# Attention over a paged cache: the new keys' probabilities of two heads transposed by one matmul

### What does this kernel compute?

```python
k_all = jnp.concatenate([kc, k], axis=1)      # 512 cached + 32 new keys
v_all = jnp.concatenate([vc, v], axis=1)
scores = jnp.einsum('bqhd,bkhd->bhqk', q, k_all) * SCALE
scores = jnp.where(valid[:, None, None, :], scores, -1e+30)
probs = jax.nn.softmax(scores, axis=-1)
o = jnp.einsum('bhqk,bkhd->bqhd', probs, v_all)
return jnp.einsum('bse,de->bsd', o.reshape(bsz, seqlen, HQ * D), Wo)
```

### What was edited?

The transposes of the cached keys stay one step at a time. The new keys' probabilities of an even step and the following odd one lie side by side and are transposed by one instruction, in the odd step, into 64 rows of PSUM. ScalarE copies both halves out in the odd step. The buffers of the new keys' transposed probabilities are four, one for each step modulo 4, in place of two times four; the rows of the sequence before are set to zero by ScalarE when a new sequence first uses a buffer. The closing matmuls with the new values become `weigh_new`: in an even step i those of steps i - 2 and i - 1. The probabilities have four buffers (two pairs) in place of three.

```diff
-    sm = sb("sm", [P, 3, KEYS + S])
+    sm = sb("sm", [P, 2, 2 * (KEYS + S)])
+    keys_at = lambda i: (0, KEYS + 2 * S)[i % 2]
+    new_at = lambda i: KEYS + S * (i % 2)
...
-    ptn = sb("ptn", [P, 2, TB, P])
+    ptn = sb("ptn", [P, 4, P])
...
         def turn_probs(i):
             pe.wait_ge(scaled, i + 1)
-            if i:
-                pe.wait_ge(pt_ready, i)
-            else:
+            if i >= 2:
+                pe.wait_ge(pt_ready, i - 1)
+            if i == 0:
                 pe.wait_ge(v_ready, NU - NR)
             for c in range(KC):
-                pe.transpose(pT[i % 2][:, P * c:P * (c + 1)], sm[:, i % 3, P * c:P * (c + 1)], m.ident[:])
-            pe.transpose(pN, sm[:, i % 3, KEYS:], m.ident[:]).then_inc(p_turned, 1)
+                last = pe.transpose(pT[i % 2][:, P * c:P * (c + 1)], sm_keys(i)[:, P * c:P * (c + 1)], m.ident[:])
+            if i % 2:
+                if i >= 3:
+                    pe.wait_ge(ptn_ready, i // 2)
+                last = pe.transpose(pN, sm[:, i // 2 % 2, KEYS:KEYS + 2 * S], m.ident[:])
+            last.then_inc(p_turned, 1)
...
             for c in range(KC):
-                pe.matmul(out, vg[:, b % 2, c, D * g:D * (g + 1)], pt[:, j, P * c:P * (c + 1)],
-                          start=(c == 0), stop=False)
-            pe.matmul(out, vn[:, b // TB, D * g:D * (g + 1)], ptn[:, j, b % TB], start=False,
+                last = pe.matmul(out_of(i), vg[:, b % 2, c, D * g:D * (g + 1)], pt[:, i % 2, P * c:P * (c + 1)],
+                                 start=(c == 0), stop=False)
+            last.then_inc(weighed, 1)
+
+        def weigh_new(i):
+            b, g = divmod(i, HK)
+            pe.wait_ge(ptn_ready, i // 2 + 1)
+            pe.matmul(out_of(i), vn[:, b // TB, D * g:D * (g + 1)], ptn[:, i % 4], start=False,
                       stop=True).then_inc(pv_done, 1)
...
             turn_probs(i)
-            if i:
+            if i % 2:
                 weigh(i - 1)
+            elif i:
+                weigh_new(i - 2)
+                weigh(i - 1)
+                weigh_new(i - 1)
...
         def leave_probs(i):
-            b, j = i // HK % TB, i % 2
+            b, g = divmod(i, HK)
+            band = lambda b: slice(S * (b % TB), S * (b % TB + 1))
             act.wait_ge(p_turned, i + 1)
+            if i % 2:
+                j = i % 4
+                if i >= 5:
+                    act.wait_ge(pv_done, i - 3)
+                if b and g < 4:
+                    act.activation(ptn[band(b - 1), j - 1:j + 1], wide(m.ident[band(b - 1)], [S, 2, P], 1), ACT.Copy,
+                                   scale=0.0)
+                act.activation(ptn[band(b), j - 1], pN[0:S], ACT.Copy)
+                act.activation(ptn[band(b), j], pN[S:2 * S], ACT.Copy).then_inc(ptn_ready, 1)
             if i >= 2:
-                act.wait_ge(pv_done, i - 1)
-            act.activation(pt[:, j], pT[j][:], ACT.Copy)
-            act.activation(ptn[S * b:S * (b + 1), j, b], pN, ACT.Copy).then_inc(pt_ready, 1)
+                act.wait_ge(weighed, i - 1)
+            act.activation(pt[:, i % 2], pT[i % 2][:], ACT.Copy).then_inc(pt_ready, 1)
```

More of the change, by code:

```diff
@@ L683, in phase_main @@
     fmax = sb("fmax", [P, 2, HK])
-    sm = sb("sm", [P, 3, KEYS + S])
+    sm = sb("sm", [P, 2, 2 * (KEYS + S)])
+    keys_at = lambda i: (0, KEYS + 2 * S)[i % 2]
+    new_at = lambda i: KEYS + S * (i % 2)
+    sm_of = lambda i: sm[:, i // 2 % 2, (KEYS + S) * (i % 2):(KEYS + S) * (i % 2 + 1)]
+    sm_keys = lambda i: sm[:, i // 2 % 2, keys_at(i):keys_at(i) + KEYS]
+    sm_new = lambda i: sm[:, i // 2 % 2, new_at(i):new_at(i) + S]
     mx = sb("mx", [P, 3])
@@ L697, in phase_main @@
     pK = bank[6][:, HK * S:HK * S + NH * P]
-    pF, pN = bank[6][:, 0:HK * S].rearrange("p (g s) -> p g s", s=S), bank[7][0:S, 0:P]
+    pF, pN = bank[6][:, 0:HK * S].rearrange("p (g s) -> p g s", s=S), bank[7][0:2 * S, 0:P]
     pJ = [bank[i][:].rearrange("p (g d) -> p g d", g=GH) for i in (2, 3, 4)]
@@ L712, in phase_main @@
         "new_turned", "new_out", "mask_ready", "scored", "maxed", "nm_ready", "probs_ready"))
+    ptn_ready, weighed = sem("ptn_ready"), sem("weighed")
     rden_ready, scaled, p_turned, pt_ready, pv_done, ot_ready = (sem(n) for n in (
@@ L897, in turn_probs @@
             pe.wait_ge(scaled, i + 1)
-            if i:
-                pe.wait_ge(pt_ready, i)
-            else:
+            if i >= 2:
+                pe.wait_ge(pt_ready, i - 1)
+            if i == 0:
                 pe.wait_ge(v_ready, NU - NR)
             for c in range(KC):
-                pe.transpose(pT[i % 2][:, P * c:P * (c + 1)], sm[:, i % 3, P * c:P * (c + 1)], m.ident[:])
-            pe.transpose(pN, sm[:, i % 3, KEYS:], m.ident[:]).then_inc(p_turned, 1)
+                last = pe.transpose(pT[i % 2][:, P * c:P * (c + 1)], sm_keys(i)[:, P * c:P * (c + 1)], m.ident[:])
[4 more added lines that the diff above has]
+            last.then_inc(p_turned, 1)
+        out_of = lambda i: pO[i // GH % 2][:, P * (i % GH):P * (i % GH + 1)]
         def weigh(i):
             b, g = divmod(i, HK)
-            half, j = i // GH, i % 2
-            out = pO[half % 2][:, P * (g % GH):P * (g % GH + 1)]
             pe.wait_ge(pt_ready, i + 1)
[L911 to L914, removed]
+            if i % GH == 0 and i // GH >= 2:
+                pe.wait_ge(ot_ready, i // GH - 1)
             if g == 0:
@@ L971, in tensor @@
                 turn_new(i // HK + 1)
+        weigh_new(STEPS - 2)
         weigh(STEPS - 1)
+        weigh_new(STEPS - 1)
         mix(0)
@@ L1014, in exps @@
                 act.wait_ge(rden_ready, i - 3)
-            act.activation(sm[:, i % 3], sm[:, i % 3], ACT.Exp, bias=nm[:, i % 3:i % 3 + 1], scale=SCALE,
+            act.activation(sm_of(i), sm_of(i), ACT.Exp, bias=nm[:, i % 3:i % 3 + 1], scale=SCALE,
                            accum_out=den[:, i % 4:i % 4 + 1]).then_inc(probs_ready, 1)
         def leave_probs(i):
-            b, j = i // HK % TB, i % 2
+            b, g = divmod(i, HK)
+            band = lambda b: slice(S * (b % TB), S * (b % TB + 1))
             act.wait_ge(p_turned, i + 1)
+            if i % 2:
[7 more added lines that the diff above has]
+                act.activation(ptn[band(b), j], pN[S:2 * S], ACT.Copy).then_inc(ptn_ready, 1)
             if i >= 2:
-                act.wait_ge(pv_done, i - 1)
-            act.activation(pt[:, j], pT[j][:], ACT.Copy)
-            act.activation(ptn[S * b:S * (b + 1), j, b], pN, ACT.Copy).then_inc(pt_ready, 1)
+                act.wait_ge(weighed, i - 1)
+            act.activation(pt[:, i % 2], pT[i % 2][:], ACT.Copy).then_inc(pt_ready, 1)
         act.wait_ge(cleared, 2)
@@ L1091, in maxes @@
                 dve.wait_ge(p_turned, i - 2)
-            dve.tensor_tensor_reduce(out=sm[:, j, 0:KEYS], in0=pS[i % 2][:], in1=mask[:, b % 2], scale=1.0,
+            dve.tensor_tensor_reduce(out=sm_keys(i), in0=pS[i % 2][:], in1=mask[:, b % 2], scale=1.0,
                                      scalar=fmax[:, b % 2, g:g + 1], op0=ALU.add, op1=ALU.max,
                                      accum_out=mx[:, j:j + 1]).then_inc(maxed, 1)
-            dve.tensor_copy(sm[:, j, KEYS:], fr[:, b % 2, g])
+            dve.tensor_copy(sm_new(i), fr[:, b % 2, g])
             dve.wait_ge(maxed, i + 1)
@@ L1099, in scale @@
         def scale(i):
-            j, d = i % 3, i % 4
+            d = i % 4
             dve.wait_ge(probs_ready, i + 1)
@@ L1103, in scale @@
             dve.wait_ge(rden_ready, i + 1)
-            dve.tensor_scalar(sm[:, j], sm[:, j], rden[:, d:d + 1], None, ALU.mult).then_inc(scaled, 1)
+            dve.tensor_scalar(sm_of(i), sm_of(i), rden[:, d:d + 1], None, ALU.mult).then_inc(scaled, 1)
         def leave_out(half):
```

### Where does the old version spend its time?

The page is one execution under the profiler, slowest core; times in us unless marked ns, Lnnn a source line. Parts: engine busy times, 40 slices in busy tenths (PEclk is TensorE's granted clock), DMA queues, the critical chain, the costliest instruction groups (busy, mean ns, idle before and its releaser), DMA issues.

```text
span 383.8 us, 6267 instructions; the slowest of 8 cores (376.4 to 383.8 us)
## 1 busy us (share of the span) xinstructions
PE 367.9 (96%) x2112; PEld 247.4 (64%) x2112; DVE 202.0 (53%) x585; ACT 192.5 (50%) x548; POOL 156.5 (41%) x270
## 2 busy tenths in 40 slices
PE   8958699999999999999999999999999999999995
PEld 3435655744454444687777877777777777777773
DVE  5767275354554533777666767676676662002001
ACT  5113175368878872565756666656757662000000
POOL 7786706265755451667072636436170000000000
PEclk9989899999999999999999999999999999999999
DMA  7768963979999215062405060503239790000000
GB/s 143 203 142 177 210 226 85 300 211 290 318 298 387 85 30 192 1 220 66 154 6 216 3 219 2 191 31 129 91 98 358 255 376 13 0 0 29 0 0 27
DMA packets 21785, 55.45 MB, mean 144 GB/s; under 512 B 3225, under 2 KB 12250, under 8 KB 19194
## 3 DMA queue, kind: packets, MB, share of 16 engines
q1 hardware_dynamic: 15690, 35.57, 31.2%
q0 software_dynamic: 5600, 19.43, 14.8%
q10 hardware_dynamic: 464, 0.06, 0.1%
HBM read 54.45 MB, written 0.61 MB: 143 GB/s over the span
## 4 chain that ended last, share of the span: by engine, by line
PE 58%; DVE 1%; issue 0%; ACT 0%
PE bank L918 15%; PE bank L932 14%; PE bank L894 14%; PE bank L903 7%; PE bank L920 4%; PE bank L904 2%; PE bank L874 1%; PE bank L940 1%; PE bank L882 0%; ACT sm_t L1015 0%; DVE sm_t L1092 0%; DVE x L1119 0%; DVE new_v L1072 0%; DVE sm_t L1104 0%; DVE rden_t L1102 0%
## 5 line engine op out<-in xcount | busy, mean ns | idle before, releaser
L848 PE MATMUL bank<-wqkv,keys 128*128 128x512 f32 x160 | 72.2, 594 | 0.0
L1015 ACT ACTIVATE sm_t<-sm_t,nm_t 128x544 f32<-128x544 f32 x64 | 47.9, 748 | 48.0 <-DVE nm_t L1097 46.2
L918 PE MATMUL bank<-pt_t,wqkv 128*128 128x128 f32 x512 | 67.7, 275 | 0.0
L781 POOL COPY keys<-wqkv 128x256 f32 x112 | 43.1, 434 | 57.7 <-issue 57.7
L894 PE MATMUL bank<-keys,q 128*128 128x512 f32 x128 | 66.2, 600 | 0.0
L918 PEld LDWEIGHTS bank<-pt_t,wqkv 128*128 128x128 f32 x512 | 62.2, 192 | 0.8
L1023 ACT ACTIVATE pt_t<-bank 128x512 f32<-128x512 f32 x64 | 37.7, 589 | 42.7 <-PE bank L904 42.6
L932 PE MATMUL bank<-wqkv,q 128*128 128x512 f32 x128 | 55.6, 595 | 0.0
L903 PEld LDWEIGHTS bank<-ident,sm_t 128*128 128x128 f32 x256 | 31.7, 141 | 34.2 <-issue 24.7
L932 PEld LDWEIGHTS bank<-wqkv,q 128*128 128x128 f32 x128 | 39.3, 308 | 15.7 <-DVE q L1110 0.8
L1092 DVE CUSTOM_DVE_ANT_0 sm_t<-bank,rope,fmax_t 128x512 f32<-128x512 f32 x64 | 47.6, 744 | 0.1
(11 more groups left out here) (161 smaller groups left out, 501.6 us busy)
## 6 DMA issues: line engine op xcount, KB each, us to landing
wqkv<-in_wqkv SPq DMA_DIRECT2D x12, 1024.0 KB, 16.8
wqkv<-in_k_pages SPq DMA_DIRECT2D x8, 1024.0 KB
wqkv<-in_wo SPq DMA_DIRECT2D x8, 1024.0 KB, 11.2
q<-kpad SPq DMA_DIRECT2D x4, 304.0 KB, 5.9
wqkv<-kpad SPq DMA_DIRECT2D x4, 304.0 KB, 10.7
wqkv<-in_wb_t SPq DMA_DIRECT2D x1, 1024.0 KB, 8.2
keys<-in_xr SPq DMA_DIRECT2D x1, 512.0 KB, 5.3
new_k<-in_x SPq DMA_DIRECT2D x1, 512.0 KB, 12.5
```

Of the source, the lines that this page charges most:

```text
L781: last = pool.tensor_copy(stage[:, b % K_RING, i:i + 1], cache[:, bass.ds(page, 1)])
L848: last = pe.matmul(pJ[u % len(pJ)].rearrange("p g d -> p (g d)"), x[:, c], weights[:, n % W_RING, c], start=(c == 0), stop=(c == LC - 1))
L918: pe.matmul(out, vg[:, b % 2, c, D * g:D * (g + 1)], pt[:, j, P * c:P * (c + 1)], start=(c == 0), stop=False)
L1015: act.activation(sm[:, i % 3], sm[:, i % 3], ACT.Exp, bias=nm[:, i % 3:i % 3 + 1], scale=SCALE, accum_out=den[:, i % 4:i % 4 + 1]).then_in ...
```

### What were the times without the change?

| | us |
|---|---|
| median of 3 runs | 384.82 (383.4 to 386.36) |
| the profiled execution, time | 385.9 |
| the profiled execution, span of its slowest core (7) | 383.8 |
| spans of the 8 cores | 376.4 to 383.8 |
| TensorE matmuls busy, of the span | 367.9 (96%) |
| VectorE busy | 202.0 (53%) |
| ScalarE busy | 192.5 (50%) |
| GpSimd busy | 156.5 (41%) |

### Faster or slower?

Slower: a run takes 0.69% more time than it did.

| | before | after |
|---|---|---|
| median of 20 runs each, us | 384.78 (382.05 to 388.61) | 387.44 (384.61 to 393.56) |
| ratio after to before | | 1.0069, 95% interval 1.0041 to 1.0096 |
| profiled execution: time, us | 385.9 | 384.6 |
| its spans by core, us | 376.4 to 383.8 | 379.5 to 382.5 |
| first to last value matmul of the cached keys, each of 8 cores, us | 191.3 to 191.4 | 193.9 to 194.1 |

A forecast was written before the change was run, and what follows sets the result against it. The prediction took the ScalarE and VectorE loop, close behind TensorE, to swallow most of the 3.5 us. It summed 0.4 us from the sequence without zeroing and perhaps 0.4 from the rest, about 0.8: 384.0 us, range 381.2 to 387.5.

The forecast's parts named there:

- The path can lose at most 3.5 us, 32 transposes of 0.11.: TensorE's chain from about 160 us on: dropping 32 of 64 new-key transposes, 0.11 us each, saves at most 3.5 us.
- TensorE sets the pace before.: From about 160 us on, TensorE's gapless chain takes 2.52 us a step, 21.0 a sequence; 20.5 after the change.
- A second loop, ScalarE and VectorE, runs close behind.: Exponential on ScalarE, reciprocal, scaling and next maximum on VectorE: 2.47 us a step alone, 21.17 per eight steps.
- Part of its 21.17 us is waiting for TensorE, and its bare length is 20.6 us a sequence.: ScalarE and VectorE loop: its 21.17 us per eight steps include waits for TensorE; bare loop estimated at 20.6.
- Uneven copies and zeroing add 0.4 us a sequence, so about 21.0.: ScalarE's odd steps: two 0.27 us copies plus zeroing near 0.38 add 0.4: about 21.0 in seven sequences, 20.6 in one.
- The sum: Loop's sequence total: about 21.0 us in seven, 20.6 in one; gain 0.4 us plus perhaps 0.4, about 0.8.
- It ends slower if the extra copies fall on the loop in full, 21.45 us a sequence, 388.0 us.: Zeroing steps: extra copies cost 0.6 us in the crowded one, 0.2 in the other; seven times 0.45 us more, 388.0.

### Why was the forecast wrong?

The forecast was 384.0 us, 0.8 us faster than before; the kernel takes 387.44, 2.7 us slower (ratio 1.0069, interval 1.0041 to 1.0096). The time lies just inside the stated range (381.2 to 387.5) and within 1%, the case given a chance of 0.80, but a gain was forecast and a loss came, so the mechanism has to be looked at and not the number.

**The main cause.** The change moved small work onto ScalarE in the wrong steps. In seven of eight sequences ScalarE zeroes old rows (0.41 us) in two odd steps, ahead of three copies, and in the second of them it also copies out the new keys' rows. The exponential of the next head then starts 0.6 us late, VectorE waits for it, and TensorE waits for VectorE (19.6 us in all between 160 and 310 us, 7.3 before). A middle sequence takes 21.63 us in place of 21.17. With the zeroing taken out it took 21.03 and the kernel 383.45 us; with the same zeroing moved to even steps it took 21.03 and 384.27 us. Between the first and the last value matmul these two kernels need 190.5 to 190.9 us, the changed one 194.0 and the one before 191.4.

Point by point:

- *The path can lose at most 3.5 us, 32 transposes of 0.11.* Right. With the zeroing in even steps and VectorE's copy of the outputs a step later, a sequence fell to 20.74 us and the attention's stretch from 191.4 to 188.2 us.
- *TensorE sets the pace before.* Right, and more so than said. I put its sequence at 21.0 us against a measured 21.17 and took the difference for the loop's doing. It is TensorE's own: the scores behind the new keys' sixteen small matmul instructions take 1.05 us in place of 0.86. With VectorE's copy of the outputs a step later and nothing else changed, the kernel before kept its 21.17 us a sequence. TensorE's new sequence is 20.74, not 20.5.
- *A second loop, ScalarE and VectorE, runs close behind.* Right as a mechanism; it is what keeps the gain back. *Part of its 21.17 us is waiting for TensorE, and its bare length is 20.6 us a sequence.* This is the first term that failed: without the zeroing the loop takes 21.03. I had counted the longer steps after the preparation of the next sequence (2.74, 2.65 and 2.53 us in place of 2.47) as waits for TensorE. None of them was. In the kernel before, on the profiled core, no exponential of the middle sequences starts more than 0.04 us after VectorE has its input ready; the three steps are long because VectorE's own operations are slower there (the 32-column copy 0.39 and 0.33 us in place of 0.18, the scaling 0.60 in place of 0.50). Without the zeroing one such step of 2.75 us is left, beside six of 2.47 and the 3.47 of the step that prepares the next sequence.
- *Uneven copies and zeroing add 0.4 us a sequence, so about 21.0.* The second failed term: 0.60 in a middle sequence, 3.3 us in all. The two small copies in odd steps cost nothing: without the zeroing the exponentials stay 2.47 us apart. The zeroing cost more than its length, since in the first of its two steps it also holds back the large copy that TensorE needs, which brings the next transposes, and ScalarE's wait for them, 0.25 us later.
- The sum: 21.03 + 0.60 = 21.63, where I had 20.6 + 0.4 = 21.0. Both errors point the same way and turn a gain into a loss. The sum was also taken from 21.0 us and not from the 21.17 that had been read: from there its own terms give 7 x 0.17 + 0.57 = 1.8 us of gain, 383.0 us.
- *It ends slower if the extra copies fall on the loop in full, 21.45 us a sequence, 388.0 us.* This is the case that came, in part. I named the step, and its 0.6 us were right (3.05 in place of 2.47 us), but the other step's 0.2 did not show (2.47 us). That 388.0 lies near 387.44 is luck: 21.45 is 0.28 us over the 21.17 of before, not 0.45, which gives 386.8 us, and the loop's bare length was again too low.

What slows VectorE's operations isn't shown by an experiment, but the traces say when it happens. In the kernel before, over all cores, 279 of the 32-column copies run while GpSimd is idle, and take 0.17 to 0.18 us; of the 120 that run mostly beside its key copies the median is 0.39. The scaling takes 0.50 us 276 times with GpSimd idle, and has a median of 0.60 in the 112 beside key copies. The Trainium skill's page "SBUF — State Buffer" (section "SBUF: two separate sides") says that VectorE and GpSimd share a pair of SBUF ports under an exclusive lock: against a VectorE operation in a mode that uses both ports, or with two inputs in SBUF, whichever engine started first keeps the pair for its whole instruction and the other waits. The slower copy and scaling would fit that; no run here took GpSimd's copies away, so it stays a guess.

### What carries over to other kernels?

When an engine is saturated, measure the next loop's bare length per period (one sequence here) before counting the engine's relief as gain: the relief was 0.44 us a period, and the next loop stood only 0.14 us below (21.03 against 21.17). A stretched step proves a wait for another engine only if the profile shows that wait; slower own operations stretch it too. And when small work is gathered in every second step, place it by each step's idle time: the same fourteen zeroings of 0.41 us cost 3.3 us over the attention where ScalarE was full, and nothing where it had over 1 us idle.

### What did the hardware show that was not expected?

- A 512-column score matmul right behind sixteen small matmul instructions (32 columns of weights each, written to four bands of 32 rows) held TensorE 1.05 us in the chain, elsewhere 0.86.
- VectorE's copy of 32 columns took 0.18 us with GpSimd idle and mostly 0.39 beside GpSimd's key copies, its scaling of 544 columns 0.50 and 0.60. A faster loop can slide such an operation under GpSimd's work and lose part of its gain: 0.50 us of 0.68 came out.
- The attention stretch repeats within 0.2 us on eight cores (191.3 to 191.4 us before), while whole spans of the same execution differ by 7 us (376.4 to 383.8), because the stages before it end at different times. For a change inside one stage the stage's own length is the far sharper measure.
